# Cosine pass of a graph layer: order of the fourth product piece, owner of the row threshold, split of the pruning

**Profile.** How to read it: one execution, slowest core, us unless ns; L and a number is a source line. 1 busy time by engine, 2 the same in 40 slices (tenths; PEclk the granted TensorE clock), 3 DMA queues, 4 the chain that set the end, 5 groups by cost and what they waited for, 6 DMA issues and landing times. The chain is left out here.

```text
span 1734.7 us, 24198 instructions
## 1 busy us (share of the span) xinstructions
PE 1483.9 (86%) x10145; PEld 632.6 (36%) x10171; DVE 1159.4 (67%) x1671; ACT 720.3 (42%) x636; POOL 320.5 (18%) x207
## 2 busy tenths in 40 slices
PE   6789998999999997777787799999996776687895
PEld 2234433434433343332332344443443232232442
DVE  0000304677505996999989798117988999889897
ACT  0000102433212775988820242115767988700441
POOL 0000000000001993333300000004973333200000
PEclk9999999999999999999999999999999999899998
DMA  9979597899799994656489999999993656499993
GB/s 401 427 288 420 226 427 293 276 346 411 293 420 379 426 420 162 227 210 231 161 332 427 422 419 426 426 426 421 410 386 119 229 210 231 162 418 426 426 425 151
DMA packets 60619, 578.40 MB, mean 333 GB/s; under 512 B 6240, under 2 KB 6496, under 8 KB 20832
## 3 DMA queue, kind: packets, MB, share of 16 engines
q1 hardware_dynamic: 60512, 576.87, 82.4%
HBM read 575.14 MB, written 1.70 MB: 333 GB/s over the span
## 5 line engine op out<-in xcount | busy, mean ns | idle before, releaser
L1423 DVE CUSTOM_DVE_ANT_1 pairs<-ps,slot 128x832 f32<-128x832 f32 x352 | 346.5, 1021 | 36.9 <-PE ps L624 20.2
L624 PE MATMUL ps<-slot,cur 128*64 128x512 f32 (+1 forms) x1536 | 281.6, 516 | 34.0 <-DVE slot L1607 20.0
L1153 ACT ACTIVATE pairs<-pairs,negmax 128x3327 f32<-128x3327 f32 x88 | 270.0, 3068 | 77.8 <-DVE negmax L1434 77.8
L574 POOL TENSOR_SCALAR cur<-pairs,row_rz 128x768 f32<-128x768 f32 x32 | 70.5, 2204 | 876.5 <-DVE row_rz L1527 871.7
L624 PE MATMUL ps<-arena 64*128 64x416 f32 (+1 forms) x1072 | 208.6, 525 | 1.2 <-DMA arena<-adj 0.7
L624 PE MATMUL ps<-hats 64*128 64x416 f32 x832 | 190.9, 573 | 13.8 <-DVE max L1423 13.2
L624 PE MATMUL ps<-slot,ones 128*32 128x128 f32 (+3 forms) x1456 | 106.7, 422 | 109.2 <-DVE slot L1578 100.6
L624 PEld LDWEIGHTS ps<-slot,cur 128*64 128x64 f32 x1536 | 103.3, 137 | 208.2 <-issue 163.3
L1169 ACT ACTIVATE arena<-pairs,cut 128x3328 fp8e4<-128x3328 f32 x52 | 159.7, 3072 | 31.6 <-DVE cut L1569 31.6
L1578 DVE SCALAR_TENSOR_TENSOR slot<-pairs,cut,slot 128x2815 f32<-128x2815 f32 (+1 forms) x52 | 165.5, 3183 | 0.1
L1199 ACT ACTIVATE hats<-ps 128x2048 int16<-128x2048 int16 (+1 forms) x28 | 42.1, 1554 | 225.8 <-PE ps L976 225.7
(11 more groups left out here) (197 smaller groups left out, 1793.1 us busy)
## 6 DMA issues: line engine op xcount, KB each, us to landing
slot<-adj SPq DMA_DIRECT2D x162, 1664.0 KB, 9.7
slot<-adj_t SPq DMA_DIRECT2D x64, 1664.0 KB, 15.6
arena<-adj_t SPq DMA_DIRECT2D x26, 1664.0 KB, 23.7
arena<-adj_t SPq DMA_DIRECT2D x52, 832.0 KB, 6.7
arena<-adj SPq DMA_DIRECT2D x15, 1664.0 KB, 15.0
pairs<-adj SPq DMA_DIRECT2D x15, 1664.0 KB, 16.2
pairs<-adj_t SPq DMA_DIRECT2D x12, 1664.0 KB, 14.3
hats<-adj SPq DMA_DIRECT2D x8, 1664.0 KB, 14.3
```

Source lines behind the costliest of these rows:

```text
L574: weighted = pool.tensor_scalar(halves(dst), product, row_rz[:, k % 3:k % 3 + 1], None, ALU.mult)
L624: return pe.matmul(o, l, r, start=start, stop=stop, skip_group_check=True)
L1153: act.activation(bufs[b][:, 0:N], bufs[b][:, 0:N], ACT.Exp, bias=negmax[:, b:b + 1], accum_out=rowsum[:, b:b + 1]).then_inc(exp_done, 1)
L1423: dve.tensor_tensor_reduce(out=pieces3(bufs[k % len(bufs)], c), in0=pieces_psum(piece_place(name, k, c)[0]), in1=pieces3(slot_of(name, k), ...
```

**Old kernel.**

| | before |
|---|---|
| median of 3 runs | 1732.79 us |
| the profiled execution | 1736.55 us |
| its span | 1734.7 us |
| TensorE matmul busy | 1483.9 us (86%) |
| VectorE busy | 1159.4 us (67%) |
| ScalarE busy | 720.3 us (42%) |
| GpSimd busy | 320.5 us (18%) |

**Reference program.**

```python
nrm = jnp.maximum(_safe_norm(x_comp, axis=1), 1e-08)
xn = x_comp / nrm[:, None]
cos = xn @ xn.T
edge_scores = jax.nn.softmax(cos * H / TAU, axis=1)
edge_mask = (edge_scores >= th_edge) & comp_mask[:, None]
H_pruned = H * edge_mask
connectivity = H_pruned.sum(axis=1)
...
vdeg = jnp.maximum(H_pruned.sum(axis=1), EPS)
edeg = jnp.maximum(H_pruned.sum(axis=0), EPS)
```

**Change tried.** The fourth piece of block `k` is issued ahead of the column sums of block `k - 2` on TensorE. GpSimd computes the cut of the first 24 blocks of a pass, as soon as the exponentials of the block are done and ahead of its share of the pruning; VectorE computes that of the last two. GpSimd's share grows from 512 to 640 columns, VectorE's shrinks from 2815 to 2687, and ScalarE sums 640.

```diff
@@ -150,7 +150,7 @@
-SHARE = 512
+SHARE = 640
 SHARED = NB - 2
@@ -579,6 +579,14 @@
+            def cut_of(it, k):
+
+                pool.wait_ge(exp_done, (2 * it + 1) * NB + k + 1)
+                one = slice(k % 2, k % 2 + 1)
+                at = place(ROW_ORDER["cos"][k])
+                pool.tensor_scalar(cut[:, one], rowsum[:, one], thresholds(it)[1], small["blocked"][:, at:at + 1],
+                                   ALU.mult, ALU.add).then_inc(row_cut, 1)
+
             def prune_share(it, k):
@@ -607,6 +615,7 @@
                 for k in range(SHARED):
+                    cut_of(it, k)
                     prune_share(it, k)
@@ -876,8 +885,8 @@
                     for k in range(2, NB):
+                        piece(k, 3)
                         columns(k - 2)
-                        piece(k, 3)
                         if k + 1 < NB:
                             for c in range(3):
                                 piece(k + 1, c)
@@ -1449,12 +1458,10 @@
             def cosine_pass(name, cut_of, prune):
                 for k in range(NB):
                     product_piece(name, k, 0)
-                    if k > 1:
+                    if k > SHARED:
                         cut_of(k - 1)
                     for c in range(1, 4):
                         product_piece(name, k, c)
-                    if k == 1:
-                        cut_of(0)
                     product_max(name, k)
                     if k:
                         prune(k - 1)
```

**Estimate beforehand.** VectorE was taken to set the pace in the cosine pass. 24 blocks times about 0.53 us, less 1.5 us, twice, gave 22 us saved: 1710 us, range 1702 to 1724 us.

**Outcome.** The kernel now needs 1.6% less time.

The changed kernel took 1704.56 us (median of 3 runs, 1703.35 to 1705.97) against 1732.79 us before: a ratio of 0.9838 with a 95% interval of 0.9815 to 0.9860, 28.2 us faster.

What follows compares the result with a forecast made beforehand.

Steps and rivals of the forecast that it cites:

- The pace of a block without waits: Cosine pass, VectorE: 7.41 us between prunes loses about 0.07 us (cut) and 0.14 us (128 columns), leaving about 7.20 us.
- The wait for the fourth piece: Cosine pass: where TensorE first works through the column sums, VectorE waits 0.96 us; the new order removes this wait.
- The first interval of a pass: Between a pass's first two prunes: no separate saving forecast; counted within the 25 intervals averaging 7.77 us.
- A start-up cost of GpSimd: Pass start: GpSimd's start-up of about 3 us falls on the first cut, delaying the first prune; 1 to 2 us charged.
- ScalarE close behind, but following: Cosine blocks: ScalarE needs about 6.8 us plus roughly 0.1 us, following VectorE if GpSimd's cut comes soon after the exponential.
- Slots free later: Cosine pass: slots come free about 2 us later, which the loads should bear.
- The strongest way to the other side: GpSimd's small cuts held up 2 us or more until VectorE's pieces end; 8.0 us a block, about 1744 us; slower 0.06.

**Why the prediction was right in its direction and its range, and where its steps missed.**

The forecast was 1710 us (1702 to 1724), about 22 us faster; measured were 1704.56 us, 28.2 us faster. The main cause of the gain is the order on TensorE: with the fourth piece put ahead of the column sums and nothing else changed, the kernel took 1716.6 us against 1732.9 us, and with the old order put back into the changed kernel it took 1720.35 us against 1704.56. The cut on GpSimd brought 8.7 us alone and 7.8 us on top of the order, the 128 columns 4.2 us on top of both.

- **The pace of a block without waits: held.** The forecast took 0.07 us for the cut and 0.14 us for 128 columns off 7.41 us and came to 7.20 us. The trace after shows 7.21 us. Each part was seen by itself: 7.41 us with the order alone, 7.34 us with the cut added, 7.21 us with the columns.
- **The wait for the fourth piece: held, without its condition.** The forecast said that some blocks are long because TensorE first works through the column sums. It does so in every block of the kernel before. The long ones are those in which the sums ran slowly: 3.15 us at a granted clock of 0.52 against 1.69 us at 1.00. After the change slow sums still occur (3.12 us at 0.53), and VectorE no longer waits on them.
- **The first interval of a pass: missed, and with it the size of the gain.** The forecast spread one saving of 0.53 us over 24 blocks, from a mean of 7.77 us over all 25 intervals of the first pass and a pace of 7.20 us after (the difference is 0.57; why the sum went by 0.53 is not said). That mean holds a first interval of 11.99 us and a last one of 3.79 us, which happen to cancel. The 23 between them averaged 7.76 and 7.69 us in the two passes and 7.25 and 7.26 us after: 11.7 and 9.8 us gained, 21.5 us together, somewhat less than 46 times 0.53 us. The first intervals fell from 11.99 and 12.00 us to 7.64 and 7.59 us, 8.8 us together, where the forecast charged a loss. The passes became 30.3 us shorter in these traces; the sum had 22.4 us. The gain of the middle blocks was put about 3 us too high and that of the first intervals some 11 us too low; that the two errors have opposite signs is luck.
- **A start-up cost of GpSimd, 1 to 2 us a pass: failed.** The forecast read the 4.52 us of GpSimd's first instruction as a start-up of about 3 us that would pass to the first cut and delay the first prune. The first cut took 0.27 us, like all others, and the first prune came 8.08 us after the first piece of its pass in both kernels (669.38 to 677.46 us before, 667.18 to 675.26 us after). The 4.52 us were a collision: the marks started at 677.53 us, 0.07 us behind VectorE's prune (677.46, 3.15 us long). With the prune's end at 680.61 and the marks' usual 1.56 us, they would end at 682.17; they ended at 682.05. VectorE then waited 1.71 us for these marks, and 2.66 us for a fourth piece behind slow sums that had started late (below). The order alone took the second wait away: the first interval fell to 9.25 us. An earlier cut lets the marks start before the prune, and order and cut together brought it to 7.67 us. What was charged as a loss was a gain of 1.6 us a pass.
- **ScalarE close behind, but following: held.** It needs 6.8 us of the 7.21: it waited 0.37 us for the maximum in a steady block. Had it become the bound, going back to 512 columns would not have made the interval longer than 7.21 us; it rose to 7.34.
- **Slots free later: harmless, as thought.** The pieces' waits for loads of the slots fell from 2.8 to 0.4 us over the kernel.
- **The strongest way to the other side**, small cuts held up on GpSimd until VectorE's pieces are over, did not occur: a cut started about 0.1 us after the exponential's row sum was read and took 0.27 us while a piece was running.

The start of the first pass in the kernel before:

```profile
677.46 3.15 DVE L1578 SCALAR_TENSOR_TENSOR slot<-pairs,cut,slot 128x2815 f32<-128x2815 f32 x1
...
682.32 1.02 DVE L1423 CUSTOM_DVE_ANT_1 pairs<-ps,slot 128x832 f32<-128x832 f32 x1 [1.71 <-POOL share_marks L589]
...
683.37 3.20 PE L624 MATMUL ps<-slot,ones 128*32 128x384 f32 x28 [4.30 <-POOL slot L592]
...
688.31 1.02 DVE L1423 CUSTOM_DVE_ANT_1 pairs<-ps,slot 128x832 f32<-128x832 f32 x1 [2.66 <-PE ps L624]
```

**What to carry to other kernels.**

Ahead of a consumer that sets the pace, order a producer's queue by who waits: what the consumer needs next goes before work that only has to be done some time in the block. Here the changing length of that work (1.7 to 3.2 us) then cost nothing. When a gain is sized from a mean interval, list the intervals first: here a long first and a short last one cancelled in the mean, and the waits of the first, 4.6 us a pass, were never looked at. And before an unusually long instruction is called a start-up, look at what ran on the engine's neighbour at that moment.

**What the runs showed of the hardware.**

GpSimd and VectorE held each other up where VectorE's prune (two operands from SBUF) met GpSimd's work. The timeline of the changed kernel at the start of the first pass:

```profile
675.04 1.90 POOL L597 TENSOR_SCALAR share_marks<-pairs,cut 128x640 bf16<-128x640 f32 x1
...
675.26 3.38 DVE L1585 SCALAR_TENSOR_TENSOR slot<-pairs,cut,slot 128x2687 f32<-128x2687 f32 x1
...
682.90 3.01 DVE L1585 SCALAR_TENSOR_TENSOR slot<-pairs,cut,slot 128x2687 f32<-128x2687 f32 x1
683.52 3.56 POOL L600 TENSOR_TENSOR slot<-slot,share_marks 128x640 f32<-128x640 f32 x1
...
690.11 3.01 DVE L1585 SCALAR_TENSOR_TENSOR slot<-pairs,cut,slot 128x2687 f32<-128x2687 f32 x1
690.25 4.05 POOL L600 TENSOR_TENSOR slot<-slot,share_marks 128x640 f32<-128x640 f32 x1
...
696.98 1.31 POOL L600 TENSOR_TENSOR slot<-slot,share_marks 128x640 f32<-128x640 f32 x1
...
697.32 3.78 DVE L1585 SCALAR_TENSOR_TENSOR slot<-pairs,cut,slot 128x2687 f32<-128x2687 f32 x1
```

A product that starts behind the prune takes 3.56 or 4.05 us instead of 1.31, and ends about 1.2 us after the prune does. One that starts 0.34 us ahead of the prune keeps its 1.31 us, and the prune takes 3.78 us instead of 3.01, and the interval that it begins is 8.00 us long instead of 7.21. The pieces, which read one operand from PSUM, show nothing of this: they took 1.02 us with and without GpSimd's work beside them, and marks and product took 1.88 and 1.31 us there. The Trainium skill, "GPSIMD Engine Reference", section 1 (Specifications), says that GpSimd shares its SBUF interfaces with VectorE and contends with instructions of VectorE that have two SBUF inputs; these rows agree. They don't show full exclusion for every pair: the first marks of the pass (one operand from SBUF) started 0.22 us ahead of the prune, kept their usual length (1.90 us), and the prune took 3.38 us, only 0.37 longer, though the two ran side by side for 1.68 us.

In the steady part GpSimd's work fits into the pieces with little to spare: the product ended at 777.26 us (775.94 and 1.32) and the next prune started at 777.45. By these rows a share much wider than 640 columns would reach into the prune, as an estimate; that was not run.
